# One stage of 128 tiles for the K, V and Q projections of a cross-attention and FFN kernel

**Trace summary.** How to read it: one execution, slowest core, us unless ns; L and a number is a source line. 1 busy time by engine, 2 the same in 40 slices (tenths; PEclk the granted TensorE clock), 3 DMA queues, 4 the chain that set the end, 5 groups by cost and what they waited for, 6 DMA issues and landing times. The chain is left out here.

```text
span 3452.5 us, 45501 instructions
## 1 busy us (share of the span) xinstructions
PE 3017.7 (87%) x14144; PEld 2431.6 (70%) x14144; DVE 2626.0 (76%) x3696; ACT 2140.3 (62%) x2742; POOL 996.1 (29%) x611
## 2 busy tenths in 40 slices
PE   5888858688769999999999799995656999999999
PEld 4777647566558888888888677764325777777787
DVE  7999969779756777667776699996574788888753
ACT  4777747567657777777777588873142565655531
POOL 3777736226112222222222255440000111111100
PEclk8999979899889999999999899996577999999999
DMA  3333432342332222222212333320022221212211
GB/s 110 127 115 112 136 129 97 116 146 91 125 122 68 80 67 79 68 80 67 78 66 67 134 121 129 116 97 19 7 91 68 68 67 61 85 61 68 75 49 52
DMA packets 181644, 303.56 MB, mean 88 GB/s; under 512 B 14848, under 2 KB 101888, under 8 KB 181504
## 3 DMA queue, kind: packets, MB, share of 16 engines
q1 hardware_dynamic: 181504, 301.94, 26.4%
HBM read 213.42 MB, written 88.47 MB: 87 GB/s over the span
## 5 line engine op out<-in xcount | busy, mean ns | idle before, releaser
L962 ACT ACTIVATE at_pth<-at_t 128x512 fp32r<-128x512 f32 x512 | 278.5, 595 | 245.1 <-PE at_t L1052 245.0
L998 DVE CUSTOM_DVE_ANT_0 at_sc<-at_s,at_mk 128x1024 f32<-128x1024 f32 x256 | 313.0, 1223 | 93.0 <-issue 92.7
L205 ACT ACTIVATE ff_nf_above<-ff_nf_raw,sharp 128x1024 f32<-128x1024 f32 x255 | 291.8, 1148 | 95.6 <-DVE ff_nf_val L220 72.8
L1013 DVE TENSOR_TENSOR at_ptl<-at_t,at_pth 128x512 fp32r<-128x512 f32 x512 | 327.6, 681 | 5.2 <-ACT at_pth L962 5.1
L205 ACT ACTIVATE pq_nf_above<-pq_nf_raw,sharp 128x1024 f32<-128x1024 f32 x240 | 263.1, 1113 | 99.3 <-DVE pq_nf_val L220 83.9
L220 DVE SCALAR_TENSOR_TENSOR ff_nf_val<-ff_nf_above,ff_nf_val 128x1024 f32<-128x1024 f32 x238 | 303.6, 1276 | 20.3 <-ACT ff_nf_above L205 18.6
L205 ACT ACTIVATE ou_nf_above<-ou_nf_raw,sharp 128x1024 f32<-128x1024 f32 x240 | 267.4, 1118 | 80.0 <-DVE ou_nf_val L220 62.5
L952 ACT ACTIVATE at_pr<-at_sc,at_low 128x1024 f32<-128x1024 f32 x256 | 295.1, 1153 | 0.6 <-DVE at_inv L1003 0.4
L117 PE MATMUL ff_g<-yT_h,ff_guh 128*128 128x512 f32 x704 | 286.5, 407 | 0.0
L220 DVE SCALAR_TENSOR_TENSOR pq_nf_val<-pq_nf_above,pq_nf_val 128x1024 f32<-128x1024 f32 x224 | 274.3, 1224 | 8.6
L220 DVE SCALAR_TENSOR_TENSOR ou_nf_val<-ou_nf_above,ou_nf_val 128x1024 f32<-128x1024 f32 x224 | 273.2, 1220 | 5.8
(11 more groups left out here) (211 smaller groups left out, 7823.3 us busy)
## 6 DMA issues: line engine op xcount, KB each, us to landing
ff_raw<-dq SPq DMA_DIRECT2D x63, 512.0 KB, 4.0
pq_raw<-in_L_xattn_wq SPq DMA_DIRECT2D x32, 512.0 KB, 5.1
q_d<-pq_res SPq DMA_DIRECT2D x32, 512.0 KB, 2.6
at_qraw<-q_d SPq DMA_DIRECT2D x64, 256.0 KB, 2.8
at_inv_row<-r_d SPq DMA_DIRECT2D x64, 256.0 KB, 3.5
o_d<-at_ot SPq DMA_DIRECT2D x64, 256.0 KB, 2.0
ou_oraw<-o_d SPq DMA_DIRECT2D x32, 512.0 KB, 4.0
ou_wraw<-in_L_xattn_wo SPq DMA_DIRECT2D x32, 512.0 KB, 4.2
```

The costliest lines, as they stand in the source:

```text
L205: act.activation(self.above[:, (s + j) % 2, 0:width], self.raw[:, s, 0:width], ACT.Relu, bias=self.sharp[:, j:j + 1], scale=SHARP).then_in ...
L962: act.activation(pt[0][:, h % 2, j * HALF:(j + 1) * HALF, (n % QT) * P:(n % QT + 1) * P], t_ps[:, j], ACT.Copy).then_inc(t_hi.sem, 1)
L998: dve.tensor_tensor_reduce(sc[:, n % 2], s_ps[:, n % 2], mk[:, bb * QT + n % QT], -1.0, -NEG, ALU.add, ALU.min, low[:, n % 2:n % 2 + 1]).t ...
L1013: dve.tensor_tensor(pt[1][sl], t_ps[:, j], f32(pt[0][sl]), ALU.subtract).then_inc(t_lo.sem, 1)
```

**Old kernel.**

| | before |
|---|---|
| median of 3 runs (lowest, highest) | 3459.49 us (3442.76, 3461.7) |
| profiled execution, its own time | 3454.41 us |
| its span | 3452.5 us |
| TensorE matmul busy | 3017.7 us (87%) |
| VectorE busy | 2626.0 us (76%) |
| ScalarE busy | 2140.3 us (62%) |
| GpSimd busy | 996.1 us (29%) |
| mean granted clock of TensorE | 0.932 |

**Task.**

```python
# cross-attention, 32 query heads and 8 key/value heads of 128
q = rope((layernorm(x) @ wq)) ; k = rope(ctx @ wk) ; v = ctx @ wv
x = x + softmax(q @ k.T / sqrt(128) + mask) @ v @ wo
x = x + router_mix(layernorm(x))             # softmax over 64, top 8, bias mix
x = x + fake_quant(layernorm(x)) @ fake_quant(ctx)
# FFN
absmax = jnp.max(jnp.abs(flat), axis=1, keepdims=True)      # blocks of 64
idx = jnp.searchsorted(bounds, flat / absmax)               # 15 bounds
dq = (NF4_CODE[idx] * absmax).reshape(shape)                # for w1, w2, w3
x = x + (silu(xn @ dq1.T) * (xn @ dq2.T)) @ dq3.T           # xn = layernorm(x)
```

**Patch.** The seven stages ahead of attention become one, `front_stage`, without a barrier inside: context batch 0 is transposed, then come 16 K tiles, 16 V tiles, 16 K tiles, 16 V tiles and 64 Q tiles. All share one ring of four PSUM banks. The transposes of batch 1 and of the normalised x stand between V tiles. The rows of x are loaded twice into a ring of three buffers: once for the statistics, once to be normalised and transposed; x is loaded a third time, for the residual sum, in the output stage. The 32 NF4 units of the stages before are all in it, and `Spread` deals their 480 steps out over the tiles by weights that were chosen for the time of VectorE. Attention's first K, V and Q are loaded from tile 100 on, into the row buffers. The two stages that clear semaphores are gone; GpSimd clears them within attention and the router. Everything in the front is unrolled, and so is the output stage's first pass. Cut to its core (lines that are only blank are left out):

```diff
+    def load_early_sync(self, sp, n, s, parts, width=D):
+        if n >= 2:
+            sp.wait_ge(self.stepped.sem, (n + 1) * NS4)
+        w = width // len(parts)
+        for k, part in enumerate(parts):
+            sp.dma_start(self.raw[:, s, k * w:(k + 1) * w], part).then_inc(self.loaded[s], 16)
...
-def clear_stage(nc):
-    with nc.Block() as block:
-        @block.sync
-        def _(sp):
-            for s in spent:
-                sp.sem_clear(s)
...
+def retired():
+    old = list(spent)
     spent.clear()
+    return old
...
+class Spread:
+    def __init__(self, units, weights, lag=1, ahead=8):
+        total = units * NS4
+        edge, run, whole = [0], 0.0, float(sum(weights))
+        for w in weights:
+            run += w
+            edge.append(int(total * run / whole + 1e-6))
+        edge[-1] = total
+        slots = len(weights) + 2 * lag + 1
+        self.units, self.slots = units, slots
+        self.steps, self.maxes, self.norms, self.finishes, self.loads, self.stores = (
+            [[] for _ in range(slots)] for _ in range(6))
+        where = {}
+        for q in range(len(weights)):
+            for k in range(edge[q], edge[q + 1]):
+                self.steps[q].append(divmod(k, NS4))
+                where[divmod(k, NS4)] = q
+        for u in range(units):
+            if u:
+                assert where[u - 1, ahead] < where[u, 0] and (u < 2 or where[u - 2, NS4 - 1] < where[u - 1, ahead])
+                self.maxes[where[u - 1, ahead]].append(u)
+                self.norms[where[u - 1, ahead] + lag].append(u)
+            end = where[u, NS4 - 1]
+            self.finishes[end + lag].append(u)
+            self.stores[end + 2 * lag].append(u)
+            if u + 2 < units:
+                self.loads[end + lag].append(u + 2)
...
+def front_stage(nc, ident, sharp, x, context, wq, wk, wv, tables, q_d, k_d, v_d, rows, units, handover):
     with ExitStack() as ctx:
-        sb, ps, sem, event = tools = make_tools(ctx, nc, tag)
-        width = max(stop for _, stop in rows)
-        cos = sb("cos", [P, width], F32)
-        sin = sb("sin", [P, width], F32)
+        sb, ps, sem, event = tools = make_tools(ctx, nc, "fr")
+        xc = [sb(f"x{n}", [P, DC, T], F32R) for n in ("h", "l")]
         raw = sb("raw", [P, 2, DC, DH], F32)
         wh = sb("wh", [P, 2, DC, DH], F32R)
         wl = sb("wl", [P, 2, DC, DH], F32R)
-        ta = sb("ta", [P, 2, 512], F32)
+        vw = [sb(f"v{n}", [P, DC, D], F32R) for n in ("h", "l")]
...
+        acc = ps("acc", [P, 4, 512])
...
+        ORDER = [("turn", m, half) for m in range(4) for half in range(2)] + [("tile", 0, 0)]
+        ORDER += [("turn", m, half) for m in range(4, 8) for half in range(2)]
+        for n in range(1, 128):
+            ORDER.append(("tile", n, 0))
+            if 24 <= n < 32 or 56 <= n < 64:
+                ORDER += [("turn", n - 16 if n < 32 else n - 40, half) for half in range(2)]
...
+        split_at = {}
+        for g in range(2, 48):
+            split_at[{8: 18, 9: 20, 16: 50, 17: 52}.get(g, first_tile(g) - 2)] = g
+        V_SPLIT = {2: 0, 5: 1, 8: 2, 11: 3, 17: 4, 19: 5, 21: 6, 23: 7}
+        COUNT_AT = {33 + 2 * t: t for t in range(TT)}
...
+        plan = Spread(len(units), [weight(kind, n) for kind, n, _ in ORDER])
...
+            def store_tile(n):
+                if is_value(n):
+                    sp.wait_ge(v_copied, value(n) + 1)
+                else:
+                    sp.wait_ge(summed, rotation(n) + 1)
+                sp.dma_start(destination(n), res[:, n % 4]).then_inc(stored[n % 4], 16)
             nf.open_sync(sp)
-            lo_out.open(sp)
-            load_head(0, 0)
-            nf.load_sync(sp, 0, 0, [unit_src(0)])
-            sp.dma_start(cos[:], cos_d).then_inc(tab_in, 16)
-            sp.dma_start(sin[:], sin_d).then_inc(tab_in, 16)
-            load_head(1, 1)
-            program(sp, body)
-            for s in range(2):
-                sp.wait_ge(stored[s], 16 * (PASSES + 1))
-            nf.close_sync(sp, [PASSES // 2] * 2)
+            load_row(0)
+            load_head(0)
+            for r in range(1, 3):
+                load_row(r)
+            sp.dma_start(cos[:], tables[2]).then_inc(tab_k, 16)
+            sp.dma_start(sin[:], tables[3]).then_inc(tab_k, 16)
+            for r in range(3, 11):
+                load_row(r)
+                if r == 4:
+                    load_head(1)
+                elif r == 5:
+                    load_unit(0)
+                elif r == 7:
+                    load_unit(1)
+            for q in range(plan.slots):
+                kind, n, half = ORDER[q] if q < len(ORDER) else ("tile", NT + q - len(ORDER), 0)
+                if kind == "tile":
+                    for r in ROW_AT.get(n, []):
+                        if r >= 11:
+                            load_row(r)
+                    if n + 2 in split_at:
+                        load_head(split_at[n + 2])
+                    if n == 49:
+                        sp.wait_ge(rotated, rotation(47) + 1)
+                        sp.wait_ge(scaled, rotation(47) + 1)
+                        sp.dma_start(cos[:, 0:512], tables[0]).then_inc(tab_q, 16)
+                        sp.dma_start(sin[:, 0:512], tables[1]).then_inc(tab_q, 16)
+                for u in plan.stores[q]:
+                    nf.store_sync(sp, u, u % 2, units[u][1], units[u][2])
+                for u in plan.loads[q]:
+                    load_unit(u)
+                if kind == "tile" and 1 <= n <= NT:
+                    store_tile(n - 1)
+                if kind == "tile" and n == 100:
+                    sp.wait_ge(turned, 48)
+                    for s in range(4):
+                        sp.wait_ge(stored[s], 16 * (96 // 4))
+                    handover.load(sp)
...
+        @block.scalar
...
+            for q, (kind, n, half) in enumerate(ORDER):
+                if q in (1, 5):
+                    high(q // 4)
+                if kind == "turn":
+                    turn_high(q, n, half)
+                else:
+                    if n in split_at:
+                        high(split_at[n])
+                    if n in V_SPLIT:
+                        high_value(V_SPLIT[n])
+                    if n == 49:
+                        act.wait_ge(var_ready, 1)
+                        act.activation(sm[:, 1, :], sm[:, 0, :], ACT.Sqrt).then_inc(root_ready, 1)
+                for u, j in plan.steps[q]:
+                    nf.above_scalar(act, u, u % 2, [j], units[u][2])
+                if kind == "tile":
+                    copy(q, n)
...
+        @block.vector
...
+            def rotate(q, n):
+                r = rotation(n)
+                a = 0 if n >= 64 else n % 2 * 512
+                src = acc[:, q % 4]
+                dve.wait_ge(copied, r + 1)
+                if r >= 2:
+                    dve.wait_ge(summed, r - 1)
+                dve.tensor_tensor(tb[0:64, r % 2], src[64:128], sin[64:128, a:a + 512], ALU.mult)
+                dve.tensor_tensor(tb[64:128, r % 2], src[0:64], sin[0:64, a:a + 512], ALU.mult).then_inc(rotated, 1)
+            def count(t):
+                r = 24 + t
+                dve.wait_ge(rows_in[r % 3], 16 * (r // 3 + 1))
+                dve.bn_stats(st[:, t, 0, :], rows[:, r % 3, 0:512])
+                dve.bn_stats(st[:, t, 1, :], rows[:, r % 3, 512:1024]).then_inc(counted, 1)
+            def norm(t):
+                r = 32 + t
+                dve.wait_ge(rows_in[r % 3], 16 * (r // 3 + 1))
+                dve.tensor_scalar(rows[:, r % 3], rows[:, r % 3], mv[:, t, 0:1], sm[:, 4, t:t + 1],
+                                  ALU.subtract, ALU.mult).then_inc(normed, 1)
             nf.open_vector(dve)
-            nf.max_vector(dve, 0, 0, 0)
-            dve.wait_ge(tab_in, 32)
-            program(dve, body)
+            for q, (kind, n, half) in enumerate(ORDER):
+                if kind == "turn":
+                    turn_low(q, n, half)
+                    continue
+                if n in V_SPLIT and n < 16:
+                    low_value(V_SPLIT[n])
+                if n == 0:
+                    dve.wait_ge(tab_k, 32)
+                if n == 1:
+                    nf.max_vector(dve, 0, 0, 0, units[0][2], len(units[0][0]))
+                if n in COUNT_AT:
+                    count(COUNT_AT[n])
+                if n == 48:
+                    dve.wait_ge(counted, TT)
+                    for t in range(TT):
+                        last = dve.bn_aggr(mv[:, t, :], st[:, t, :, :].rearrange("p a b -> p (a b)"))
+                    after(last)
+                    dve.tensor_scalar(sm[:, 0, :], mv[:, :, 1], EPS, None, ALU.add).then_inc(var_ready, 1)
+                if n == 51:
+                    dve.wait_ge(root_ready, 1)
+                    after(dve.reciprocal(sm[:, 2, :], sm[:, 1, :]))
+                    after(dve.tensor_tensor(sm[:, 3, :], sm[:, 0, :], sm[:, 2, :], ALU.mult))
```

(261 more changed lines are left out.)

316 lines of the change are left out of this document (85 added, 231 removed).

**Estimate beforehand.** VectorE was taken to bound the front: 858 us, some 10 us of it within a 38 us fill, plus 6 us drain, start attention's K at 892 instead of 1001.10 us; 3459 less 109 is 3350 us (3315 to 3395).

**Effect.** New time over old: 0.9749, so faster.

The changed kernel takes 3366.05 us (median of 4 runs, 3362.54 to 3367.97) against 3452.59 us for the kernel before (4 runs, 3442.76 to 3461.7): a ratio of 0.9749, 95% interval 0.9715 to 0.9783, or 87 us less. The kernel before stood at 3459.49 us ahead of the prediction; a fourth execution moved its median to 3452.59 us. The profiled execution of the changed kernel spans 3366.1 us.

What follows compares the result with a forecast made beforehand.

Steps and rivals of the forecast that it cites:

- VectorE sets the pace ahead of attention: In the front, ahead of attention: VectorE, not TensorE, sets the pace; its work stays and is only moved.
- The change removes boundaries with cold starts: Between front stages: fills and drains that idle VectorE go; attention's first low part of K comes 109 us earlier.
- The sum: Whole front: 858 us, some 10 us of it within a 38 us fill, and a 6 us drain; attention's K at 892 us.
- fill: Start of the front: 38 us, below the 49.53 us before, with some 10 us of the summed work falling into it.
- between, while units run: In the front, between fill and drain: idle time of VectorE while NF4 units run, forecast as 42 us.
- drain: End of the front, into attention: 6 us, with attention's loads already there.
- the price of a unit: NF4 units in the front: 21.4 us each, taken from a K stage; 31.5 units are 674 us.
- The size of a step: NF4 steps on VectorE: 1.224 us each, fourteen of them 17.1 us of a unit.
- The rival: In the front: steps dealt over tiles couple engines tighter, 7.7 us a tile, kernel about 3488 us; chance of slower 0.03.

**Why the prediction was right.**

Forecast were 3350 us (3315 to 3395); measured 3366 us, 87 us less than before where 109 us less were forecast. The direction, the engine that sets the pace and the mechanism (boundaries between stages in which that engine stands idle) held. The gain was a fifth smaller, as the idle time that stays was taken too small. Up to where attention begins, the forecast missed by 23 us; the whole time missed by 16 us, as the median of the kernel before also came out 7 us lower than the forecast started from. That part of the nearness is luck.

**VectorE sets the pace ahead of attention: shown for the Q tiles.** With one half-height product left out in the 64 Q tiles, 44 us of VectorE's work, the kernel lost 39 us. Had TensorE set the pace, whose matmuls are listed as busy for 88% of the same stretch, the time would have stayed as it was. For the K and V tiles it is argued from busy shares and was not tested: VectorE is busy for 95% of the first K section (50 to 141 us), where TensorE's matmuls are listed at 96% and its weight loads at 78%, and for 89% and 91% of the two V sections.

**The change removes boundaries with cold starts: shown, and it is the main cause.** With four meetings of all engines put back and each section made to start without anything loaded, split or scaled ahead, the kernel took 3413 us, 47 us more than the changed one, and attention began 47.8 us later; with the four meetings alone it began only 12.9 us later. With the clearing of the semaphores and attention's first loads put back in their old place, it began 7.1 us later. So 47.8 + 7.1 = 55 us of the 85.8 us by which attention begins earlier are shown by putting idle time back, if the two add up, which no run with both tested. Another 13.8 us are work that VectorE no longer does (V's low parts, 19.6 us before and 5.8 us after), by the trace alone. The last 17 us were not taken apart. They hold the transposes that stood between Q and K, a boundary with 25.2 us of idle VectorE where the cold start that stood for it has 18.4 us, and the start of the kernel, where VectorE now idles 10.7 us more.

**The sum.** The forecast put attention's start at 892 us, and it came at 915.3 us. VectorE's work was right: 816 us of the 892 us, and 816.2 us were measured. All the miss is idle time, forecast as 76 us and measured as 99.1 us:

| idle time of VectorE | forecast, us | measured, us |
|---|---|---|
| fill, up to the first NF4 step | 28 | 33.9 |
| between, while units run | 42 | 57.4 |
| drain, from VectorE's last pass to attention's K | 6 | 7.7 |

The kernel before already had 58 us of such idle time between its boundaries, so this part did not grow; it was forecast too small.

**The step that failed most: the price of a unit.** A unit is the NF4 rounding of 128 rows, fifteen steps. The forecast took 21.4 us for it from a K stage and used that for all 31.5 units. It holds 1.3 us of idle time (20.0 us are its sixteen large passes of 1.2 us on VectorE and two small ones). In the K tiles of the changed kernel that is what came: 8.7 us for 6.7 units, 1.3 us each. In the Q tiles it was 23.9 us in 415 us, some 15.5 units, 1.5 us each. In the V tiles it was 24.5 us for 9.7 units, 2.5 us each. The view by stretches of the changed kernel (the stretch, its length, the busy us of TensorE's matmuls, its weight loads, VectorE, ScalarE and GpSimd, the granted clock, the DMA share, GB/s): the first K section, then each V section in two halves, the second half with transposes between its tiles.

```profile
50.45:141.00 90.55, 86.77 (x374) 70.79 (x373) 86.36 (x89) 66.07 (x70) 62.07 (x39) 0.98 0.38 122
...
141.00:207.00 66.00, 46.65 (x181) 36.69 (x181) 55.43 (x52) 55.05 (x56) 25.88 (x13) 0.84 0.34 116
207.00:262.00 55.00, 49.00 (x237) 39.37 (x235) 52.03 (x56) 47.45 (x58) 9.53 (x5) 1.00 0.47 158
...
369.00:417.00 48.00, 40.10 (x168) 32.01 (x166) 39.91 (x40) 39.07 (x40) 12.31 (x6) 0.96 0.27 94
417.00:486.00 69.00, 54.44 (x260) 45.06 (x261) 66.14 (x72) 54.98 (x65) 11.43 (x6) 0.88 0.37 122
```

VectorE idles 10.6 and 8.1 us in the two first halves and 3.0 and 2.9 us in the two second ones. ScalarE is as full in both, 83% and 81% against 86% and 80%, so a full ScalarE by itself does not make the loss. The timeline shows where it arises:

```profile
153.73 0.58 ACT L639 ACTIVATE fr_res<-fr_acc 128x512 f32<-128x512 f32 x1
154.21 1.05 ACT L622 ACTIVATE fr_wh<-fr_raw 128x1024 fp32r<-128x1024 f32 x1
...
155.16 2.14 ACT L213 ACTIVATE fr_nf_above<-fr_nf_raw,sharp 128x1024 f32<-128x1024 f32 x2
...
156.30 3.88 DVE L228 SCALAR_TENSOR_TENSOR fr_nf_val<-fr_nf_above,fr_nf_val 128x1024 f32<-128x1024 f32 x3 [1.00 <-ACT fr_nf_above L213]
```

ScalarE copies a tile and makes a high part of the next weights, 1.6 us in all, before its next NF4 pass, and VectorE, which in these tiles has little but NF4 steps to do, runs out of them and waits 1.0 us. Eight such waits and one behind a copy and a table load make 9.2 us in the V tiles. Three more, 3.1 us, are for the first step of a unit that GpSimd scaled late. None of them falls in a second half, where VectorE makes the low parts of the transposes meanwhile, and in the K and Q tiles it has the rotation. With one product of the rotation left out in the Q tiles, VectorE's listed waits for ScalarE there rose from 2.1 to 11.3 us, which fits this. No run gave VectorE other work in the V tiles, so there it is read from the trace.

**The fill.** The forecast ended it at 38 us, below the 49.5 us at which the kernel before began its first projection tile; the changed kernel begins that tile at 22.8 us, but its first NF4 step comes only at 50.45 us (53.06 us before). The first NF4 step of the changed kernel, then that of the kernel before, on the timeline:

```profile
50.45 1.21 DVE L224 TENSOR_SCALAR fr_nf_val<-fr_nf_above 128x1024 f32<-128x1024 f32 x1
```

```profile
53.06 1.23 DVE L216 TENSOR_SCALAR pq_nf_val<-pq_nf_above 128x1024 f32<-128x1024 f32 x1 [3.35 <-ACT pq_nf_above L205]
```

VectorE's idle time ahead of that step is 33.9 us, where 28 us were forecast and 23.2 us had been before. Loading is only its first part. VectorE's longest waits up to 50.45 us (us in total, times, longest us):

```profile
DVE fr_xl L679 <- ACT fr_xh L632: 17.3, 6, 8.6
DVE fr_tb L689 <- ACT fr_res L639: 15.8, 2, 9.3
```

The second, 15.8 us, is for ScalarE's copies of the first two tiles, which wait for TensorE. The order of the program has both tiles, with the last transposes between them, ahead of the first NF4 step, since the weights that `Spread` is given for these tiles (0 and 0.3, against 2 to 4 for the others) are too small for a step. Whether steps dealt to them would shorten the fill was not tested.

**The size of a step held.** The NF4 step of 128x1024 took 1224 ns in the kernel before and 1221 ns in the changed one. The Trainium skill ("VectorE: DVE Perf Modes", the section on the TRN2 errata) gives (N + 151)/0.96 ns for a float32 tensor_tensor add and reports it as exact for N = 512 and 2048; an estimate by it for N = 1024 is 1224 ns. By that, the trace agrees: V's low parts, a float32 tensor_tensor of 128x1024, took 1226 ns each in the kernel before.

**The rival did not come.** The forecast feared 7.7 us a tile from steps dealt out one by one over the tiles. The Q tiles took 6.6 us each (481.0 to 904.5 us for 64 copies of a tile), as in the four-tile passes before; the V tiles took 7.4 us, with the transposes among them.

**What to carry to other kernels.**

Ask of every boundary between stages not what the meeting costs but what is cold behind it: here a meeting of all engines cost 3 us and a meeting with cold loads, splits and scalings 12 us, and in the kernel before a boundary held up to 25 us of idle time. Price the merge by the idle time of the engine that sets the pace, stretch by stretch, and check that engine by taking a known piece of its work away, in each kind of stretch. Take the price of a repeated unit from each kind of stretch in which it will run, since the idle time within it differs (1.3 us in K tiles, 1.5 us in Q tiles, 2.5 us in V tiles): ask what the engine has to do while its supplier is busy with something else. Merging did not remove the first fill: the first NF4 step came 2.6 us earlier than before, with 10.7 us more of idle VectorE ahead of it.

**What the runs showed of the hardware.**

TensorE's granted clock was lower where TensorE had been idle. It is 0.94 ahead of attention in the changed kernel, and 0.90 in the kernel before, with its longer gaps; with four meetings and cold starts put back it is 0.50 in the first two of those starts, the level of 1.2 GHz, over 14 and 19 us in which TensorE was busy for 0.8 and 5.4 us. What the lower clock cost there was not measured. And the part behind attention's start took 2436.6 us in one profiled execution, that of the kernel with the four meetings alone, and 2451 to 2454 us in the five others, though that kernel is the same as the changed one from there on: differences of some 10 us between kernels are better read at a point of the trace than from whole times.
